# Attention in one Trainium2 kernel: each maximum chunk moved ahead of a score matmul, and three ScalarE copies moved behind the first exponentials

**Profile.** The page is one execution under the profiler, slowest core; times in us unless marked ns, Lnnn a source line. Parts: engine busy times, 40 slices in busy tenths (PEclk is TensorE's granted clock), DMA queues, the critical chain, the costliest instruction groups (busy, mean ns, idle before and its releaser), DMA issues. The chain is left out here.

```text
span 3266.3 us, 52620 instructions
## 1 busy us (share of the span) xinstructions
PE 3136.1 (96%) x18656; PEld 2174.2 (67%) x18656; DVE 2073.7 (63%) x5630; ACT 1352.6 (41%) x3047; POOL 1735.2 (53%) x1059
## 2 busy tenths in 40 slices
PE   7999999799999999999999999999879999999997
PEld 5888888555555555555555555555469999988886
DVE  7677765566666666666666666666435555555554
ACT  3222222156666566656666666666611111111121
POOL 2222222258887787878787878788812222222221
PEclk9999999799999999999999999999989999999998
DMA  5333332413212222222122221231152332222221
GB/s 177 117 125 126 117 110 84 124 30 81 64 34 71 73 57 59 60 68 67 51 57 67 74 64 37 68 80 38 55 186 85 88 84 78 78 78 78 78 78 39
DMA packets 214054, 260.03 MB, mean 80 GB/s; under 512 B 48160, under 2 KB 131616, under 8 KB 213792
## 3 DMA queue, kind: packets, MB, share of 16 engines
q1 hardware_dynamic: 213792, 256.68, 27.2%
HBM read 165.85 MB, written 90.24 MB: 78 GB/s over the span
## 5 line engine op out<-in xcount | busy, mean ns | idle before, releaser
L1019 ACT ACTIVATE probs<-ps_s 128x512 f32<-128x512 f32 (+3 forms) x2368 | 954.9, 500 | 472.3 <-PE ps_s L1131 466.1
L959 POOL TENSOR_TENSOR total<-total,probs 128x2048 f32<-128x2048 f32 (+6 forms) x288 | 809.4, 2811 | 33.1 <-POOL total L959 2.7
L1131 PE MATMUL ps_s<-qp,kp 97*128 97x512 f32 (+3 forms) x2368 | 778.6, 378 | 7.9 <-ACT probs L1019 3.9
L1131 PEld LDWEIGHTS ps_s<-qp,kp 97*128 97x128 f32 x2368 | 423.8, 191 | 383.9 <-ACT probs L1019 176.0
L1065 DVE CUSTOM_DVE_ANT_0 masked<-ps_d,mask_diag 128x512 bf16<-128x512 f32 (+2 forms) x678 | 427.3, 635 | 207.8 <-PE ps_d L1110 203.7
L1110 PE MATMUL ps_d<-kp,qp 96*128 96x512 f32 (+3 forms) x1360 | 514.9, 386 | 29.7 <-DMA ident_sb<-ident_dram 16.6
L1149 PE MATMUL ps_o<-probs,v_a 128*32 128x512 f32 (+6 forms) x4736 | 481.5, 494 | 21.8 <-POOL probs L935 13.1
L1068 DVE TENSOR_REDUCE part_max<-ps_d 128x1 f32<-128x512 f32 (+4 forms) x606 | 344.4, 572 | 112.2 <-PE ps_d L1110 103.5
L1345 POOL TENSOR_TENSOR rstd<-var_eps,minus_half_f 128x1 f32<-128x1 f32 x96 | 52.9, 551 | 549.9 <-DVE var_eps L1417 549.9
L1110 PEld LDWEIGHTS ps_d<-kp,qp 96*128 96x128 f32 x1360 | 260.9, 193 | 110.7 <-DVE part_max L1065 41.7
L329 POOL TENSOR_TENSOR swapped<-swapped,cos_sin 128x512 f32<-128x512 f32 x80 | 128.9, 1611 | 351.4 <-DVE swapped L418 351.4
(11 more groups left out here) (131 smaller groups left out, 5172.5 us busy)
## 6 DMA issues: line engine op xcount, KB each, us to landing
qp<-q_hi SPq DMA_DIRECT2D x128, 256.0 KB, 3.8
xin<-x_dram SPq DMA_DIRECT2D x32, 512.0 KB, 4.0
q_hi<-hi SPq DMA_DIRECT2D x64, 256.0 KB, 2.0
q_lo<-lo SPq DMA_DIRECT2D x64, 256.0 KB, 2.4
qp<-q_lo SPq DMA_DIRECT2D x64, 256.0 KB, 4.5
o_all<-o_sb SPq DMA_DIRECT2D x64, 256.0 KB, 2.2
ctx_t<-o_all SPq DMA_DIRECT2D x32, 512.0 KB, 6.2
inv<-inv_sums SPq DMA_DIRECT2D x128, 128.0 KB, 5.9
```

Of the source, the lines that this page charges most:

```text
L959: pool.tensor_tensor(into[:, :, start:end], into[:, :, start:end], probs[gs % 4][:, :, start:end], ALU.add).then_inc(added, 1)
L1019: last = act.activation(probs[gs % 4][:, h, start:end], ps_s[tile % 3][:, start:end], ACT.Exp)
L1131: mm = pe.matmul(ps_s[tile % 3][:, start:end], kp[w // UPB % 2][0:3 * HD + 1, key * P:(key + 1) * P], qp[w % 4][0:3 * HD + 1, h, start:end ...
```

**Timings so far.**

| what | value |
|---|---|
| median time | 3269.59 us (3269.51 to 3269.66) |
| profiled execution: time, span | 3268.0 us, 3266.3 us |
| busy share of the span, PE / DVE / ACT / POOL | 96% / 63% / 41% / 53% |
| busy, 700 to 1000 us (attention), PE / DVE / ACT / POOL | 292.96 / 203.09 / 181.22 / 238.53 us of 300 |
| granted TensorE clock there | 1.00 |
| ACT waits, 700 to 2250 us, before copying sums / outputs / rows | 79.5 / 34.8 / 89.5 us |
| PE waits for GpSimd's masked exponentials, 700 to 2250 us | 14.6 us |

**Task.**

```python
x = x + _layernorm(attn(_layernorm(x)))
x = x + _layernorm(ffn(_layernorm(x)))
# attn, with q, k after rope:
scores = einsum('bqhd,bkhd->bhqk', q, k) / 32
scores = where(mask, scores, finfo.min)
probs = softmax(scores, axis=-1)          # the row maximum is subtracted
ctx = einsum('bhqk,bkhd->bqhd', probs, v)
out = ctx @ w_dense.T + b_dense
```

**Change tried.** In TensorE's loop over a stretch the chunk is issued before the score matmul instead of after it, and the shares are counted so that one chunk stands ahead of the first score. In ScalarE's loop the three copies, which stood ahead of the exponentials of a stretch, are issued within them: the row's behind the first exponential, the output's and the sum's behind the second.

```diff
             for k, w in enumerate(unit_of):
-                if w > 0 and k == phase0[w]:
-                    out_o(w - 1)
-                if w > 0 and k == phase0[w] + 2:
-                    out_sum(w - 1)
-                for what, unit, _ in items_in[k]:
-                    if what == "row":
-                        row(unit)
                 for gs in slots_in[k + 1] if k + 1 < NPH else ():
                     for h in range(QPG):
                         exponents(gs, h)
+                        if h == 0:
+                            for what, unit, _ in items_in[k]:
+                                if what == "row":
+                                    row(unit)
+                        if h == 1 and w > 0 and k == phase0[w]:
+                            out_o(w - 1)
+                        if h == 1 and w > 0 and k == phase0[w] + 2:
+                            out_sum(w - 1)
                 if job_at(k) is not None:
                     split_high(job_at(k))
...
                 for n, (gs, h) in enumerate(tiles):
-                    scores(gs, h)
-                    upto = (n + 1) * len(some) // len(tiles)
+                    upto = n * len(some) // len(tiles) + 1
                     maxima(some[done:upto])
                     done = upto
+                    scores(gs, h)
                 maxima(some[done:])
```

**Estimate beforehand.** TensorE's queue was taken to bound attention, with about 80 us of waits for VectorE that the change touches. The terms -65 - 10 + 20 + 30 = -25 us gave about 3244 us, faster by 0.8%, range 3205 to 3278 us.

**Effect.** About level: a run takes 0.24% more time than it did.

The changed kernel takes 3277.23 us (3271.3 to 3281.28) where the kernel before, timed beside it, takes 3269.54 us (3261.8 to 3274.42): a ratio of 1.0024, 95% interval 1.0017 to 1.0031. It is slower by 0.24%, where 0.8% faster was forecast; the time lies at the upper end of the stated 3205 to 3278 us.

The account below looks back on a forecast made before the run.

Parts of the forecast that it names:

- What bounds the stretch: In attention TensorE's queue sets the time; its chunks wait for VectorE to reduce the chunk three before, 80 us.
- how much of that an earlier start gives back: VectorE starts one matmul earlier, about 0.22 us, about a single wait's size, so 65 of 80 us go.
- the strongest way to the other side: VectorE's work fills the stretch: only 25 us come back, copies' new waits cost 55, about 3300 us; slower given 0.16.
- A gain that was sized too small: Moving the copies lets the first exponential start sooner, saving the fourth score matmul perhaps 10 us in all.
- The row's copy: Once per unit, the third chunk behind the row waits 0.5 us for its bank, 30 us in all.
- The output's copy: In each unit's first stretch the weighing waits about 0.3 us for this later-ending copy, 20 us in all.

Follow-up runs that it names:

- the order alone: Kernel before with each chunk issued ahead of its score matmul and ScalarE's copies left ahead of the exponentials: 3234.29 us, ratio 0.9893.

**Why the prediction was wrong.**

- **What bounds the stretch: right.** The prediction said that TensorE's chunks (the matmuls from which VectorE takes the row maxima) wait for VectorE, which must reduce the chunk three before, about 80 us in all. With each reduction cut to the first 64 columns of its chunk, the others left out, and nothing else changed, the kernel before went from 3270 to 3184.5 us.
- **The step that failed: how much of that an earlier start gives back.** The prediction took 65 of the 80 us, because the start gained by putting the chunk first is about as long as a single wait. With the chunk first and all copies left in their place the kernel took 3234.3 us, only 35 us less. Added up over the trace of the changed kernel, the idle time ahead of chunks' weight loads that waited for VectorE (beyond the usual gap) fell by 40 us, from 88.6 to 48.7. The waits of the fifth chunk of a stretch fell from 70.0 to 16.6 us, but those of the fourth, which now comes sooner too, rose from 12.3 to 26.4 us. What is left is VectorE's work, not its start: with 64-column reductions it is gone (1.0 us), and the order alone falls from 3234 to 3193 us. The prediction had named this as the strongest way to the other side (VectorE's work fills the stretch, 25 us come back, the copies cost 55), and held it less likely.
- **A gain that was sized too small.** Score matmuls were to wait about 10 us less for exponentials, through the copies' move. With the copies alone moved they did, by 9 us (41.0 to 31.9). But the order alone took away 18 us (to 22.6), which was not foreseen, and both together 22.6 us (to 18.4).
- **The row's copy: mechanism right, size off.** The row of maxima passes through the same three banks as the chunks, so the third chunk behind a row waits for the copy. Forecast 30 us, measured 46.1 us of late weight loads in 62 stretches, 0.74 us each. The prediction had that chunk due 1.2 us into the stretch and the copy over after 1.7 us; in the median of the 62, TensorE was ready for the chunk after 0.75 us, and the copy was over after 1.49 us. The Trainium skill's page "Perfetto Trace Analysis" (Optimization Strategy) says that the same bubble, repeated, can mean that PSUM has no place for the next tile; this ring of three banks, with its 62 waits, agrees.
- **The output's copy: right.** The first weighing of a unit (V times the exponentials) was to wait 20 us in all for the copy that empties its bank. The first stretches of the 63 later units became 14.5 us longer, and with the order alone 4.0 us shorter. With the copy one exponential later it was 41.4 us longer, one earlier 3.6 us shorter.
- **The main cause of the outcome:** the moved row's and output's copies hold PSUM banks that TensorE wants within the stretch, and that costs more than the order brings. The order alone takes 3234.3 us (ratio 0.9893), the order with all three copies moved 3277.2 us (1.0024), and with the row's and output's copies put back and only the sum's moved 3232.2 us (0.9884). So the two copies cost 1.4%, the order gains 1.1 to 1.2%, and the sum's copy is free. That it is the bank and not the copy's place: with the row's transpose and copy both moved to the end of the stretch, so later still, no chunk waited for the row's copy (46.1 us in the changed kernel).
- **The sum.** Forecast were -65 us for the order and -10 + 30 + 20 = +40 us for the copies. Measured, the order by itself gave -35 us, and the copies on top of it +43 us. So the miss in the time is the order's. That the copies' sum came out near is partly luck: the row cost 16 us more than forecast, the exponentials gave 6 us less, and some 17 us of waits for GpSimd, on which the prediction has no term, went away behind the row's stall. Of the 8 us by which the changed kernel is slower, 4.6 lie between the stretches' first weight load and their weighing, and 2.6 between the weighing and the next stretch.
- **Not foreseen: GpSimd.** In stretches whose exponentials GpSimd must mask, the weighing waits for it. With the order alone these waits rose from 21.0 to 39.0 us, which is one reason why it gained only 35 us; in one such stretch GpSimd added for 4.29 us before it masked. With the copies moved too they are 22.1 us. An order of GpSimd's work that avoids them was not tried.

**What to carry to other kernels.**

Before a copy out of PSUM is moved later, ask who wants its bank next and when: a copy whose bank comes up again in the same stretch belongs in front, while one whose bank rests for a stretch (here the sum's, behind the second exponential) cost nothing by moving. A wait that an earlier start should remove goes only as far as the waited-for engine has slack; the next request in the ring then waits instead, so price the wait of each place in the ring, not their sum. And where two changes come together, run each alone: here the order by itself was the faster kernel.

**What the runs showed of the hardware.**

The record of a VectorE reduction out of PSUM has a large fixed part: 0.69 us for 512 columns and 224 ns for 64, so an eighth of the columns still takes a third of the time. The masked form is followed by a read of the accumulator, 83 ns. But the records overlap, as in the kernel before, behind the masked reduction that began at 1505.11:

```profile
1505.72 0.08 DVE L1065 DVE_READ_ACCUMULATOR2_ANT part_max<- 128x1 f32 x1
1505.72 0.69 DVE L1068 TENSOR_REDUCE part_max<-ps_d 128x1 f32<-128x512 f32 x1
...
1506.33 0.68 DVE L1065 CUSTOM_DVE_ANT_0 masked<-ps_m,mask_diag 128x512 bf16<-128x512 f32 x1
```

Back to back, the starts are 0.61 us apart at 512 columns, with the accumulator's read or without it, and about 0.14 us at 64 (medians of that trace): the read adds nothing there, and short reductions cost a quarter, not a third. The Trainium skill's page "VectorE: DVE Perf Modes" (The TRN2 errata) gives (N + 151) / 0.96 ns for another operation, an fp32 `tensor_tensor` add of N columns. Estimates by it would be 691 and 224 ns, and the durations of these reductions agree with it.
